# Combining the two expert shares on TensorE, and LayerNorm ahead of attention moved to ScalarE with a shift from GpSimd

**Profile.** The page is one execution under the profiler, slowest core; times in us unless marked ns, Lnnn a source line. Parts: engine busy times, 40 slices in busy tenths (PEclk is TensorE's granted clock), DMA queues, the critical chain, the costliest instruction groups (busy, mean ns, idle before and its releaser), DMA issues.

```text
span 718.8 us, 15806 instructions
## 1 busy us (share of the span) xinstructions
PE 558.7 (78%) x4902; PEld 452.4 (63%) x4902; DVE 416.0 (58%) x1232; ACT 329.0 (46%) x826; POOL 283.6 (39%) x373
## 2 busy tenths in 40 slices
PE   4619999993577999988248888823789999878997
PEld 3519999993455666666238777722556666556776
DVE  6865676756977777775641111128777777764223
ACT  2205555552215565655016656633166566554442
POOL 1324767653232334334036777742323433430000
PEclk9558999996879999999559999975999999989999
DMA  8325777777142233501025555552323333014451
GB/s 259 107 82 180 241 231 243 233 245 215 33 99 71 71 84 85 127 10 45 16 81 150 158 149 153 154 133 56 81 71 84 92 88 79 4 55 130 135 160 53
DMA packets 78418, 85.22 MB, mean 119 GB/s; under 512 B 10649, under 2 KB 56737, under 8 KB 76641
## 3 DMA queue, kind: packets, MB, share of 16 engines
q1 hardware_dynamic: 68608, 71.75, 35.2%
q0 software_dynamic: 4992, 10.23, 4.7%
q10 hardware_dynamic: 4736, 2.23, 1.2%
HBM read 69.11 MB, written 14.55 MB: 116 GB/s over the span
## 4 chain that ended last, share of the span: by engine, by line
PE 57%; DVE 18%; DMA 7%; ACT 6%; POOL 6%; issue 5%; ACTq 0%; SPq 0%; DVEq 0%; POOLq 0%
PE bank L1378 12%; PE bank L1391 7%; PE bank L1456 5%; PE bank L1485 4%; ACT arena L693 4%; PE bank L1664 4%; PE bank L1474 4%; PE bank L1653 4%; DMA arena<-rows_dram,gidx 3%; DVE arena L1098 3%; PE bank L1459 3%; POOL y_dram L508 2%; PE bank L1503 2%; POOL arena L502 2%; DVE hn L863 2%
## 5 line engine op out<-in xcount | busy, mean ns | idle before, releaser
L1098 DVE TENSOR_REDUCE arena<-bank 128x2 f32<-128x512 f32 (+1 forms) x192 | 127.3, 687 | 37.4 <-PE bank L1459 37.2
L552 POOL TENSOR_SCALAR_AFFINE_SELECT arena<-arena 128x512 f32<-128x512 f32 x128 | 78.3, 635 | 151.6 <-ACT arena L693 151.6
L693 ACT ACTIVATE arena<-bank 128x512 f32<-128x512 f32 x192 | 99.0, 603 | 48.8 <-PE bank L1474 48.8
L1456 PE MATMUL bank<-kp,qp 128*128 128x256 bf16 (+1 forms) x512 | 75.4, 250 | 10.5 <-DVE arena L1098 6.3
L1378 PE MATMUL bank<-kp,arena 128*128 128x128 f32 x624 | 78.0, 280 | 0.0
L1378 PEld LDWEIGHTS bank<-kp,arena 128*128 128x128 f32 x624 | 74.8, 197 | 0.0
L994 DVE SCALAR_TENSOR_TENSOR kp<-bank,cols,kp 128x128 f32<-128x128 f32 x156 | 44.1, 345 | 45.3 <-ACT kp L637 45.1
L1003 DVE TENSOR_TENSOR arena<-bank,b2row 128x128 f32<-128x128 f32 x39 | 11.4, 292 | 94.6 <-PE bank L1391 94.6
L1474 PE MATMUL bank<-qp,kp 128*128 128x256 bf16 (+1 forms) x512 | 57.8, 247 | 10.3 <-DMA qp<-mT 5.7
L1459 PE MATMUL bank<-mask_q,ident_bf 128*128 128x256 bf16 (+1 forms) x192 | 60.0, 312 | 0.0
L1456 PEld LDWEIGHTS bank<-kp,qp 128*128 128x128 bf16 x512 | 36.1, 98 | 35.5 <-DVE arena L1098 20.8
(11 more groups left out here) (204 smaller groups left out, 1077.4 us busy)
## 6 DMA issues: line engine op xcount, KB each, us to landing
wide<-in_e_w SPq DMA_DIRECT2D x79, 256.0 KB, 3.0
arena<-in_W1a SPq DMA_DIRECT2D x39, 256.0 KB
arena<-in_W1b SPq DMA_DIRECT2D x39, 256.0 KB
qk_dram<-arena SPq DMA_DIRECT2D x48, 128.0 KB, 1.8
qp<-qk_dram SPq DMA_DIRECT2D x16, 192.0 KB
kp<-qk_dram SPq DMA_DIRECT2D x16, 192.0 KB
arena<-in_W SPq DMA_DIRECT2D x8, 256.0 KB, 5.5
rows_dram<-hn SPq DMA_DIRECT2D x8, 256.0 KB, 2.5
```

The lines of the kernel that those rows point to most:

```text
L552: pool.affine_select(out=v, in_=v, compare_op=ALU.is_ge, fill=0.0, base=0, pattern=[[0, HG], [1, P]], channel_multiplier=-1).then_inc(s.cu ...
L693: act.activation(prob[:, gr % 2, t * BLK:(t + 1) * BLK], bank[4 + t][:], ACT.Exp, scale=ATT_SCALE).then_inc(s.exp, 1)
L1098: dve.tensor_reduce(mmax[:, int(u >= 4), h:h + n], bank[2 + u % 2][:].rearrange("p (h k) -> p h k", h=n), AX.X, ALU.max).then_inc(s.red, 1)
L1456: pe.matmul(dst[:, j * keys:(j + 1) * keys], qp[:, r, h + t * P:h + (t + 1) * P], kp[:, r, h:h + keys], start=(j == 0), stop=False, skip_g ...
```

**Starting point.**

- median time of the kernel: 722.83 us
- profiled execution, its own time: 720.57 us
- span in its trace: 718.8 us
- busy PE / DVE / ACT / POOL: 558.7 / 416.0 / 329.0 / 283.6 us
- window 176 to 200 us (first handoff): PE, DVE, ACT, POOL busy; granted clock: 12.24, 20.87, 7.73, 4.47 of 24 us; 0.78
- window 476 to 500 us (second handoff): PE, DVE, ACT, POOL busy; granted clock: 5.13, 17.57, 7.74, 7.29 of 24 us; 0.50

**Computes.**

```python
h0 = L0_cond(x)                      # base matmul + LoRA, per sequence
xn = h0 * rsqrt(mean(h0**2) + eps) * ln_w
x = x + sum over the top-2 of 8 experts of w_e * (silu(xn@W1a_e+b1a_e) * (xn@W1b_e+b1b_e) @ W2_e + b2_e)
z = L1_cond(x)                       # per-sequence mixed matrix + bias; z0 = z
for l in range(2):
    h = layernorm(z) * ln1_w[l] + ln1_b[l]
    q, k, v = h@wq+bq, h@wk+bk, h@wv+bv          # 16 heads of 8
    z = z + softmax(causal(q k^T / sqrt(8))) v @ wo + bo
    h = layernorm(z) * ln2_w[l] + ln2_b[l]
    # l = 0: each token goes to its top-2 of 8 experts; l = 1: each sequence does
    z = z + sum of w_e * (gelu(h@w1_e+b1_e)@w2_e + b2_e)
return x + z
```

**Modification.** The scaled sum of the two shares becomes matmuls: during the expert loop ScalarE fills 32 matrices of 128 x 128, the identity scaled by each token's share (`scale_matrix`), and TensorE multiplies both outputs by them and sums in PSUM (`turn_y`). In the first stage this also transposes; in the second the residual reads PSUM. `combine` on VectorE and its ScalarE half are gone. LayerNorm ahead of attention stays on VectorE for block 0; for blocks 1 to 3 VectorE negates the mean, GpSimd multiplies it by rstd (`shift`), and ScalarE computes z * rstd + shift (`normalized`). The bias of v is no longer added to v: bv @ wo is computed ahead of the handoff (`value_bias`) and joins bo (`out_bias`). v leaves PSUM through ScalarE, from banks 6, 7, 1 and 6 again; the second pair of sequences' q and k is projected earlier in the queues of TensorE and VectorE, the first two units of scores stand ahead of the last v matmuls, and the wait of the first scores for all of v is gone.

```diff
@@ -227,6 +229,10 @@
 
+        scales = side.rearrange("p (i n) -> p i n", i=2 * NT)
+        MIX_BANK = (6, 7, 1, 2)
+        VALUE_BANK = (6, 7, 1, 6)
+
...
@@ -526,7 +532,13 @@
                 pool.memset(v[:, :, HD:HD + 1], 1.0).then_inc(s.vinit, 1)
-                power(norm1[l].var, norm1[l].rstd, l)
+                for j in range(NBLK):
+                    power(norm1[l].var, norm1[l].rstd, l, (j,))
+                    if j:
+                        v = slice(TB * j, TB * (j + 1))
+                        pool.wait_ge(norm1[l].rstd, NBLK * l + j + 1)
+                        pool.tensor_tensor(shift[:, v], mv[:, v, 0], rstd[:, v], ALU.mult
+                                           ).then_inc(norm1[l].shift, 1)
@@ -539,9 +551,14 @@
                 values(1, 1)
+                if l == 1:
+                    pool.wait_ge(g.z_ok, 2 * NBLK)
+                    pool.memset(ones8, 1.0).then_inc(q.ones, 1)
+                    pool.memset(euler, float(np.e)).then_inc(q.ones, 1)
+                pool.wait_ge(g.out_bias, l + 1)
                 for j in range(NBLK):
                     zb = z[:, TPB + TB * j:TPB + TB * (j + 1), :]
-                    pool.tensor_tensor(zb, zb, mid(row(f"bo{l}"), TB), ALU.add).then_inc(s.zb, 1)
+                    pool.tensor_tensor(zb, zb, mid(out_bias[:], TB), ALU.add).then_inc(s.zb, 1)
...
@@ -640,6 +655,14 @@
 
+                def scale_matrix(i):
+                    if i == 0:
+                        act.wait_ge(prep[m].we, m + 1)
+                        if m:
+                            act.wait_ge(g.yT_mm, NBLK)
+                    act.activation(scales[:, i, :], ident[:], ACT.Copy, scale=pair[:, 2 + i // NT, i % NT:i % NT + 1]
+                                   ).then_inc(x.w2k, 1)
+
@@ -648,19 +671,16 @@
                     nonlinear(n)
+                    if 2 <= n < 2 * NT + 2:
+                        scale_matrix(n - 2)
                 for k in range(YT):
                     act.wait_ge(sct[k], (m + 1) * SCT[k])
                 for j in range(NBLK):
                     at = DUMP + N + BLK * j
                     act.dma_start(y_pairs[m][:, 1, TB * j:TB * (j + 1), :],
                                   y_dram[m][at:at + BLK, :].rearrange("(t p) d -> p t d", p=P)).then_inc(y_ld[j], 16)
-                act.wait_ge(prep[m].we, m + 1)
-                y0 = y_pairs[m][:, 0]
-                for t in range(NT):
-                    if t % TB == 0:
-                        act.wait_ge(y_ld[t // TB], (m + 1) * Y_LD)
-                    act.activation(y0[:, t, :], y0[:, t, :], ACT.Copy, scale=pair[:, 2, t:t + 1]
-                                   ).then_inc(x.w2k, 1)
+                act.wait_ge(x.bvT, m + 1)
+                act.activation(weT[:], bank[6][:, 0:P], ACT.Copy).then_inc(x.bv_col, 1)
@@ -728,14 +748,26 @@
                     act.sem_inc(s.onT, BANK_FREE)
+                def normalized(j):
+                    act.wait_ge(norm1[l].shift, (NBLK - 1) * l + j)
+                    for t in range(TB * j, TB * (j + 1)):
+                        hn_t = act.activation(hn[:, t, :], z[:, TPB + t, :], ACT.Identity, bias=shift[:, t:t + 1],
+                                              scale=rstd[:, t:t + 1])
+                    hn_t.then_inc(norm1[l].hn_act, 1)
+
+                normalized(1)
                 normal(0)
                 normal(1)
                 for a in range(2):
                     part(a, a, 0)
                     part(a, a, 1)
-                    if a == 0:
-                        normal(2)
-                        normal(3)
+                    normalized(2 + a)
+                    normal(2 + a)
+                    if a == 1:
+                        for j in range(NBLK):
+                            act.wait_ge(s.v_mm, l * PER["v_mm"] + j + 1)
+                            act.activation(hn[:, TB * j:TB * (j + 1), :].rearrange("p t d -> p (t d)"),
+                                           bank[VALUE_BANK[j]][:], ACT.Copy).then_inc(s.v, 1)
...
@@ -854,7 +886,11 @@
                 v = slice(TB * j, TB * (j + 1))
-                dve.tensor_scalar(var[:, v], mv[:, v, 1], LN_EPS, None, ALU.add).then_inc(s.var, 1)
+                done = dve.tensor_scalar(var[:, v], mv[:, v, 1], LN_EPS, None, ALU.add)
+                if signal:
+                    done.then_inc(s.var, 1)
+                else:
+                    line(done)
@@ -1017,15 +1053,6 @@
 
-            def combine(m, j):
-
-                y0, y1 = y_pairs[m][:, 0], y_pairs[m][:, 1]
-                for t in range(TB * j, TB * (j + 1)):
-                    dve.wait_ge(moe[m].w2k, NT * m + t + 1)
-                    ins = dve.scalar_tensor_tensor(out=y0[:, t, :], in0=y1[:, t, :], scalar=pair[:, 3, t:t + 1],
-                                                   in1=y0[:, t, :], op0=ALU.mult, op1=ALU.add)
-                ins.then_inc(moe[m].comb, 1)
-
@@ -1041,9 +1068,10 @@
 
-                dve.wait_ge(moe[1].comb, NBLK + j + 1)
+                dve.wait_ge(g.yT_mm, NBLK + j + 1)
                 zj = z[:, TPB + TB * j:TPB + TB * (j + 1), :]
-                dve.tensor_tensor(zj, zj, y_pairs[1][:, 0, TB * j:TB * (j + 1), :], ALU.add).then_inc(g.z_ok, 1)
+                dve.tensor_tensor(zj, zj, bank[MIX_BANK[j]][:].rearrange("p (t d) -> p t d", t=TB), ALU.add
+                                  ).then_inc(g.z_ok, 1)
@@ -1070,12 +1098,6 @@
                     dve.sem_inc(s.z, BANK_FREE)
-
-                def value(j):
-
-                    dve.wait_ge(s.v_mm, l * PER["v_mm"] + j + 1)
-                    dve.tensor_tensor(hn[:, TB * j:TB * (j + 1), :], bank[2 + j][:].rearrange("p (t d) -> p t d", t=TB),
-                                      mid(row(f"bv{l}"), TB), ALU.add).then_inc(s.v, 1)
@@ -1154,55 +1176,45 @@
                     dve.wait_ge(g.z_ok, NBLK * l + j + 1)
-                    statistics(n1, j)
-
-                combine(l, 0)
+                    statistics(n1, j, signal=not j)
+                    if j:
+                        v = slice(TB * j, TB * (j + 1))
+                        dve.tensor_scalar(mv[:, v, 0], mv[:, v, 0], -1.0, None, ALU.mult).then_inc(n1.var, 1)
+
+                dve.wait_ge(moe[l].bv_wo, l + 1)
+                dve.tensor_tensor(out_bias[:], bank[6][:, P:2 * P], row(f"bo{l}"), ALU.add).then_inc(g.out_bias, 1)
                 if l == 0:
-                    combine(0, 1)
                     residual0(0)
-                    combine(0, 2)
                     residual0(1)
                     hidden(0)
                     known(0)
-                    combine(0, 3)
+                    residual0(2)
                     hidden(1)
                     normal(n1, 0)
-                    residual0(2)
                     known(1)
+                    residual0(3)
                     hidden(2)
-                    residual0(3)
-                    normal(n1, 1)
                     project(0)
-                    known(2)
                     rest(0, 0)
                     hidden(3)
                     rest2(0, 0)
+                    known(2)
                 else:
                     residual1(0)
                     known(0)
-                    combine(1, 1)
                     residual1(1)
                     normal(n1, 0)
                     known(1)
-                    combine(1, 2)
-                    normal(n1, 1)
                     residual1(2)
                     project(0)
-                    combine(1, 3)
                     rest(0, 0)
+                    residual1(3)
+                    rest2(0, 0)
                     known(2)
-                    rest2(0, 0)
-                    residual1(3)
-                normal(n1, 2)
+                project(1)
                 known(3)
-                normal(n1, 3)
-                value(0)
-                project(1)
-                value(1)
                 rest(1, 1)
-                value(2)
                 rest2(1, 1)
-                value(3)
@@ -1311,7 +1323,10 @@
 
-                pe.wait_ge(s.hn, NBLK * s.turn + j + 1)
+                if s in norm1 and j:
+                    pe.wait_ge(s.hn_act, (NBLK - 1) * s.turn + j)
+                else:
+                    pe.wait_ge(s.hn, (1 if s in norm1 else NBLK) * s.turn + j + 1)
@@ -1407,10 +1422,24 @@
 
-            def turn_y(j):
-                pe.wait_ge(moe[0].comb, j + 1)
+            def value_bias(l):
+                x = moe[l]
+                pe.transpose(bank[6][:, 0:P], row(f"bv{l}"), ident[:]).then_inc(x.bvT, 1)
+                pe.wait_ge(x.bv_col, l + 1)
+                pe.matmul(bank[6][:, P:2 * P], weT[:], att_w[:, l, 3, :], start=True, stop=True).then_inc(x.bv_wo, 1)
+
+            def turn_y(m, j):
+                pe.wait_ge(y_ld[j], (m + 1) * Y_LD)
+                pe.wait_ge(moe[m].w2k, (m + 1) * 2 * NT)
+                to = bank[MIX_BANK[j] if m else j]
+                if m and j == 0:
+                    pe.wait_ge(g.out_bias, 2)
                 for t in range(TB):
```

(45 more changed lines are left out.)

**Outcome.** Change in run time: +1.2%.

The changed kernel takes 733.90 us median against 723.01 us, 10.9 us more. The measured ratio is 1.0116 (95% interval 1.008 to 1.0151), which is 8.4 us slower (5.8 to 10.9). One of the four runs of the kernel before took 801.22 us, in a slow state of the chip; the ratio is of the fast runs alone, and it is not the quotient of the two medians, which is 1.0151. The profiled execution took 731.65 us with a span of 729.9 us, 11.1 us over the span before.

A forecast was written before the change was run, and what follows sets the result against it. The prediction took the two expert-to-attention handoffs, each a serial chain through all engines, as what counts. First scores 1.8 and 1.3 us later, plus perhaps 0.2 us each, were summed as +3 us: 725.5 us, range 719 to 731.

The forecast's parts named there:

- The sum's own terms: Both handoffs: first scores about 1.8 us later in the first and 1.3 us in the second.
- the 0.2 us for each handoff: Both handoffs: perhaps 0.2 us each lost to v matmuls put between the scores.
- Block 0's hT behind block 1's normalisation: ScalarE's queue in the handoffs: hT of block 0 waits for block 1, about 1.6 us later first, 2.6 us second.
- the end of block 1's power on GpSimd: Second handoff: block 1's power ended at 490.17 us before and was expected hardly sooner; block 0's hT must wait for it.
- block 0's z had been put 2 us sooner: First handoff: combining by matmuls, with the transposes included, was given a 2 us gain.
- four activations: ScalarE's normalisation of block 1, ahead of hT of block 0: four activations of 1.28 us after a 0.3 us shift.
- The combining matmuls: Handoffs: eight float32 matmuls at 1.92 us replace the first combine's ScalarE scaling and VectorE work, about 1.7 us.
- 0.5 us had been allowed as a gain: Second handoff: combining by matmuls was given a gain of about 0.5 us.
- what VectorE was spared: Handoffs: four 1.23 us combines each, three of four normalisations and v copies leave VectorE; saving mostly off the path.
- The rest of ScalarE's series: After block 0's hT: normalisations 2 and 3, hT copies and q, k splits queue serially, each waiting for another engine.
- The 64 scale matrices: Expert loops: about 0.37 us each could lengthen every tile, 24 us, 747 us in all; doubted, slower overall given 0.05.
- The full clock through the handoffs: Handoffs: if TensorE keeps its full clock, the kernel could take 718 us; faster by over 2% given 0.03.

**Why the prediction was wrong.**

The forecast was 725.5 us, 719 to 731, slower by about 3 us; the kernel took 733.90 us, 8.4 us slower by the ratio of 1.0116. The direction was right, and so was one of the causes, the order of ScalarE's queue. The size was not, and the order of VectorE's queue was left out. The sum's own terms, 1.8 and 1.3 us, give 3.1 us, or 3.5 us with the 0.2 us for each handoff that is named beside them; that slip is small against the miss.

**Main cause.** The change takes work off VectorE, but its queues let blocks wait behind one another. In the first handoff, from the landing of the shares (the first work on the outputs read back from DRAM) to the first scores, VectorE's busy time fell from 26.14 to 16.48 us while the stretch grew from 32.47 to 38.67 us. The two handoffs, up to the negation of the first maxima, hold 9.7 of the 11.1 us by which the profiled spans differ. Three moves in the queues, with no work added or removed, brought the stretch to 31.05 us at 16.49 us of VectorE, and the kernel to 0.993 of the time before (0.9902 to 0.9958). The moves: hT of block 0 (the block transposed and weighted, from which q, k and v are projected) ahead of ScalarE's normalisation of block 1, block 2's statistics ahead of the projection of q and k on VectorE, and block 3's normalisation ahead of the split of the second q and k on ScalarE.

**Block 0's hT behind block 1's normalisation: seen, but sized too small.** It was put at 1.6 us in the first handoff and 2.6 us in the second. Measured from the landing, hT started 3.5 us later (15.41 against 11.95 us) and 4.9 us later (12.86 against 7.98 us). The larger error was the end of block 1's power on GpSimd, which its normalisation waits for and which was taken to come hardly sooner or later than before: in the second handoff it came 1.8 us later (11.00 against 9.22 us after the landing), and in the first only 0.7 us sooner (13.55 against 14.29 us), where block 0's z had been put 2 us sooner. A smaller mis-sized term is the normalisation: four activations were taken at 1.28 us, as the old scaling of a share, and took 1.65 us. The Trainium skill ("ScalarE: Activation LUTs", What ACT_TABLE_LOAD costs) says that each per-partition pointer operand adds about 93 ns to an activation. The traces agree: with scale alone from a column the old scaling of a share took 386 ns, and with scale and bias the normalisation took 478 ns, 92 ns more. It is not so for every activation here: a scale matrix, with its scale alone from a column, took 416 ns.

**The combining matmuls: priced at half.** Eight float32 matmuls were put at 1.92 us from a row of x8, but that row was four matmuls of v: the trace has two records for each float32 matmul that is not a transpose, and one for each transpose. In the second handoff a block's eight matmuls held the residual back for 3.8 us (487.09 to 490.91), at the same granted clock of 0.50 as that row, and block 0's z was ready 4.5 us after the landing against 2.4 us before, where 0.5 us had been allowed as a gain. The residual of the kernel before, 1.70 us after the landing at 480.95:

```profile
482.65 0.69 DVE L1046 TENSOR_TENSOR z<-z,arena 128x512 f32<-128x512 f32 x1
```

In the first handoff, where the transposes went with them, z of block 0 came 7.05 us after the landing against 7.01 us, not 2 us earlier. But this is not the main cause: with the normalisation put back on VectorE and the combining left on TensorE, the kernel took 0.9915 of the time before (0.9886 to 0.9945).

**The step that was missed: VectorE's queue.** The sum looked for delays on ScalarE only, and took what VectorE was spared as a gain or as off the path. In the first handoff the statistics of block 2 had stood ahead of the split of q and k, in the second between its two parts, and the change put them behind it. There, in the first handoff, VectorE stood still, 4.0 us for the projection and 3.0 us for the first part of the split, with block 2's z ready at 188.44 us; the statistics started at 198.28 us. From the landing that is 23.5 against 16.1 us, and 18.6 against 13.7 us in the second handoff. With hT of block 0 alone moved ahead they started after 20.3 us in the first, so 3.2 of these 7.4 us belong to that delay. Moving the statistics ahead of the projection, alone, shortened the two handoffs by 1.91 and 3.48 us; moving hT of block 0 alone, by 2.56 and 0.85 us.

**The rest of ScalarE's series: named, but undersized.** Block 3's shift was ready at 203.71 us in the first handoff and its normalisation began at 206.81 us, behind hT of block 2 and the two parts of the second split. With all these delays the first scores came 6.2 and 3.6 us later from the landing, not 1.8 and 1.3 us. The 0.2 us set aside for v matmuls between the scores can't be told from these: from the first scores to the negation it took 8.88 us in both handoffs, against 9.37 and 8.53 us before.

**Right.** The 64 scale matrices were named as the way to a far slower end, 24 us, and they cost nothing of that size. They took 0.416 us each, against 0.37 us in the forecast (which called that a quarter of 1.28 us; the quarter is 0.32 us). The first pair of shares landed at 174.79 us against 175.14 us before, with the first 32 matrices ahead of it. From the end of the first handoff to the landing in the second, with attention 0 and the second expert loop between, it took 264.75 against 263.97 us. The profiles of the four other kernels with these matrices have 265.50 to 268.48 us there, so a cost of a few microseconds is not ruled out. The full clock through the handoffs, named as the way to a faster end, did not come: the granted clock from the landing to the first scores was 0.74 of 2.4 GHz against 0.79 before in the first handoff, and 0.72 against 0.58 in the second, which grew longer even so.

**Open.** Normalisation on ScalarE was not shown to gain anything by itself: with the three moves the kernel took 0.993 of the time before, with normalisation back on VectorE 0.9915, and the intervals overlap. How the gain of the remaining half divides among combining, the copies of v and the lifted wait was not tried, nor block 3's move alone, so the shares of the three moves are not known. The 0.78 and 0.97 us outside the handoffs were not traced to a cause.

**What to carry to other kernels.**

When work moves from a loaded engine to an idle one, read the order of both queues before the busy times: the freed engine's later work must not stand behind a round trip, and the new work must not stand ahead of an earlier block's next step. Here the same work on the same engines took 38.67 or 31.05 us by order alone. When a row prices a new instruction, count what the row's x stands for: a float32 matmul was two records here.

**What the runs showed of the hardware.**

- A float32 128x128 matmul left two records, of 275 ns in the median (the combining matmuls, 64 records for the 32 of a handoff), while a transpose of the same size left one. At their shortest in the first handoff four transposes took 0.65 us in the kernel before, and four matmuls of v 1.05 us in the changed one. Eight combining matmuls took 1.95 us at a granted clock of 1.00, and the first eight of the second handoff 3.82 us at 0.50.
- A float32 activation of 128x128 from SBUF to SBUF took 386 ns (the old scaling of a share) or 416 ns (a scale matrix) with its scale from a column, and 478 ns with scale and bias from columns.
